# A graph network kernel: node and edge pipelines lag one step more, and target rows are carried on VectorE

## What was changed

Four things are done. (1) The node pipeline takes the statistics of the second tanh one step later (unit `s-4` instead of `s-3`), and what follows from them too; the store and the residual sum of a unit move along. (2) In the first edge pass the messages, the running sums, the targets' products and their tanh are made one step later, for unit `t-1` instead of `t`. (3) In the overlay stage the four gathers per step that GpSimd issued for the targets' rows of `h` are replaced by one plain load of four rows per partition, in descending order, and four multiply-adds per step on VectorE that carry a target's row down to all its edges; they alternate with the node pipeline's four last residual operations. (4) For that, the second edge pass writes zeros in place of `h` except for a target's last edge: one small product more per step goes into the negated mean, and one into the inverse root. The diff, cut to its core (`...` where lines are left out):

```diff
+            def load_rows(u):
...
+                if u.within(EU):
+                    if u.number == 0:
+                        sp.wait_ge(s_ends.sem, 64)
+                    if (u - R).exists:
+                        sp.wait_ge(back[(u - R).slot], back.upto(u - R, 32))
+                    n = G - 1 if u.number == 0 else G
+                    sp.dma_start(hd3[:, u.slot, 0:n, :], h_dst[0:ES, :].rearrange("(p t) d -> p t d", p=P)
+                                 [:, bass.ds(u.times(-G, T - G), n), :]).then_inc(rows_in[u.slot], 16)
+
             def store_overlay(u):
                 if u.within(EU):
-                    sp.wait_ge(hd3_got[u.slot], hd3_got.upto(u, 16 * G))
-                    sp.dma_start(edge_rows(hd_tab, u), hd3[:, u.slot]).then_inc(back[u.slot], 16)
+                    sp.wait_ge(s_hold.sem, s_hold.at(u.times(G, G - 1)))
+                    sp.dma_start(hd_tab[0:ES, :].rearrange("(p t) d -> p t d", p=P)[:, bass.ds(u.times(-G, T - G), G), :],
+                                 hd3[:, u.slot]).then_inc(back[u.slot], 16)
                     sp.wait_ge(hs3_laid[u.slot], hs3_laid.upto(u, 16 * G))
                     sp.dma_start(edge_rows(h_src, u), hs3[:, u.slot, :, 0:D]).then_inc(back[u.slot], 16)
...
-                store(sum_tab[0], sums, sum_stored, a, EU, s_sum, G)
-                store(x_dst, xd, xd_stored, a, EU + 1, s_bd)
+                store(sum_tab[0], sums, sum_stored, a - 1, EU, s_sum, G)
+                store(x_dst, xd, xd_stored, a - 1, EU + 1, s_bd)
                 store(z_src, edge.a1, zs_stored, a - 2, EU, edge.s_a1_std)
-                store(z_dst, ad, zd_stored, a - 2, EU + 1, s_zd)
+                store(z_dst, ad, zd_stored, a - 3, EU + 1, s_zd)
...
+                load_rows(c)
...
+                    gather(hd3[:, 0, G - 1, :], h_dst, idx[:, T - 1, 3:4], ROWS - 1, s_ends.sem)
+                    pool.wait_ge(s_ends.sem, 48)
+                    pool.wait_ge(s_rows_out.sem, 48)
+                    scatter(h_dst, idx_fix[:, 2:3], ends[:, 0, 0:D], ES - 1, s_ends.sem)
+                    pool.wait_ge(s_ends.sem, 64)
...
-                before_dmas(6, u)
-                for g in range(G):
-                    gather(hd3[:, u.slot, g, :], h_dst, ixr[:, u.slot, g, 3:4], ROWS - 1, hd3_got[u.slot])
...
-                if c is edge and t.within(n + 1):
-                    copy_ut(k, DA, s_udt, s_utd, t)
-                if c is node and (t - 4).within(n):
-                    if (t - 4 - R).exists:
-                        act.wait_ge(c.s_o.sem, c.s_o.upto(t - 4 - R))
-                    relu_x1(c, 0, G, t - 4, t)
+                if c is edge and (t - 1).within(n + 1):
+                    copy_ut(k, DA, s_udt, s_utd, t - 1)
...
-                if c is edge and t.within(n + 1):
-                    m = 1 if t.number == n else G
-                    pe.wait_ge(s_bd.sem, s_bd.upto(t))
-                    turn(bd[:, w], k, DA, s_udt, m)
+                d = t - 1
+                if c is edge and d.within(n + 1):
+                    m = 1 if d.number == n else G
+                    pe.wait_ge(s_bd.sem, s_bd.upto(d))
...
+                w, u = s.c % 2, s - 4
                 beside = u.within(NU)
                 series(s, 0)
+                if (s - S2 - 3).within(EU + 1):
+                    hide_mean(s - S2 - 3, w)
+                if (s - 6).within(NU):
+                    add_out(node, s - 6)
                 for g in range(G):
+                    series(s, 1 + g)
                     if beside:
                         scaled(node, u, 1, G, w, g)
-                    series(s, 1 + g)
-                if (u + 1).within(NU):
-                    add_be1(node, u + 1)
                 series(s, 5)
-                if (u - 2).within(NU):
-                    add_out(node, u - 2)
+                if (s - 2).within(NU):
+                    add_be1(node, s - 2)
                 series(s, 6)
 
             def deviation(c, w):
...
+            def hide_mean(u, w):
+
+                dve.tensor_tensor(held_mean[:, w, :], e2.nmean[0][:, w, G:2 * G], fct2[:, u.slot, :, 5],
+                                  ALU.mult).then_inc(s_heldm.sem, 1)
+
+            def hide_rows(u, w):
+
+                dve.wait_ge(s_heldm.sem, s_heldm.upto(u))
+                dve.tensor_tensor(held_rstd[:, w, :], e2.rstd[0][:, w, G:2 * G], fct2[:, u.slot, :, 5], ALU.mult)
+                dve.tensor_tensor(e2.nb[:, w, :], held_mean[:, w, :], e2.rstd[0][:, w, G:2 * G],
+                                  ALU.mult).then_inc(e2.s_nb.sem, 1)
+
+                if c is node and (u - R).exists:
...
+            def hold_link(u, g):
+
+                if u.number == 0 and g == G - 1:
+                    return
+                if u.number != 0 or g != G - 2:
+                    dve.wait_ge(s_hold.sem, s_hold.at(u.times(G, G - 2 - g)))
+                after = hd3[:, u.slot, g + 1, :] if g < G - 1 else hd3[:, (u - 1).slot, 0, :]
+                dve.scalar_tensor_tensor(out=hd3[:, u.slot, g, :], in0=after, scalar=fct3[:, u.c % 2, g, 6:7],
+                                         in1=hd3[:, u.slot, g, :], op0=ALU.mult, op1=ALU.add
+                                         ).then_inc(s_hold.sem, 1)
+
+            def hold_factors(u):
+
+                if u.within(EU):
+                    dve.tensor_copy(fct3[:, u.c % 2], fac[:, bass.ds(u.times(-G, T - G), G), :]).then_inc(s_cont.sem, 1)
+
+            def node_rows_and_hold(t, u, w):
+
+                c, v = node, t - 4
+                dve.wait_ge(c.s_z.sem, c.s_z.upto(v))
+                dve.wait_ge(c.s_xb.sem, c.s_xb.upto(v))
+                dve.wait_ge(s_cont.sem, s_cont.upto(u))
+                dve.wait_ge(rows_in[u.slot], rows_in.upto(u))
+                for g in range(G):
+                    i = residual_row(c, v, 1, G, w, g)
+                    if g == G - 1:
+                        i.then_inc(c.s_x1.sem, 1)
+                    hold_link(u, G - 1 - g)
...
-                u = t - 4 - c.late
+                u = t - 5
-                u = t - 3 - c.late
+                u = t - 4
-                    i = tile_stats(b + G, c.a2[:, u.c % c.a2.shape[1]], G)
+                    i = tile_stats(b + G, c.a2[:, u.slot], G)
-                if e1 and (t - 2).within(n + 1):
-                    dve.wait_ge(s_ad.sem, s_ad.upto(t - 2))
-                    i = tile_stats(b + 2 * G, ad[:, (t - 2).slot, :, 0:D], 1 if (t - 2).number == n else G)
+                if e1 and (t - 3).within(n + 1):
+                    dve.wait_ge(s_ad.sem, s_ad.upto(t - 3))
+                    i = tile_stats(b + 2 * G, ad[:, (t - 3).slot, :, 0:D], 1 if (t - 3).number == n else G)
...
-                if (t - 3).within(NU):
-                    apply_x1(c, t - 3, 1, G, w)
+                if (t - 5).within(NU):
+                    neg_mean(c, t - 5, w)
+                u = t - S3 - 1
+                if u.within(EU):
+                    node_rows_and_hold(t, u, w)
+                elif (t - 4).within(NU):
+                    apply_x1(c, t - 4, 1, G, w)
...
+                    dve.tensor_tensor(msg[:], c.u[:, k.c % 2, :, 0:D],
+                                      coef[:, k.c % 2, 0, :].unsqueeze(2).broadcast_to([P, G, D]), ALU.mult
+                                      ).then_inc(s_msg.sem, 1)
+                        dve.tensor_tensor(coef[:, w, 0, :], c.rstd[0][:, w, 0:G], fct[:, t.slot, :, 0], ALU.mult)
+                    dve.tensor_tensor(coef[:, w, 1, 0:m], c.rstd[0][:, w, 2 * G:2 * G + m], fct[:, t.slot, 0:m, 1],
+                d = t - 3
...
-                    dve.tensor_tensor(msg[:], c.u[:, w, :, 0:D],
-                                      coef[:, w, 0, :].unsqueeze(2).broadcast_to([P, G, D]), ALU.mult
-                                      ).then_inc(s_msg.sem, 1)
-                    if a1:
-                        add_be1(c, t - 2)
-                    dve.wait_ge(s_msg.sem, s_msg.upto(t))
-                    if (t - R).exists:
-                        dve.wait_ge(sum_stored[(t - R).slot], sum_stored.upto(t - R))
-                    dve.wait_ge(s_ud.sem, s_ud.upto(t))
+                if a1:
+                    add_be1(c, t - 2)
+                if k.within(n):
+                    dve.wait_ge(s_msg.sem, s_msg.upto(k))
+                    if (k - R).exists:
+                        dve.wait_ge(sum_stored[(k - R).slot], sum_stored.upto(k - R))
+                    dve.wait_ge(s_ud.sem, s_ud.upto(k))
-                        sum_link(sums, fct, msg, t, g, s_sum)
+                        sum_link(sums, fct, msg, k, g, s_sum)
-                        target_sum(t, g)
-                else:
-                    if a1:
-                        add_be1(c, t - 2)
```

More of the change, by code:

```diff
@@ L65 @@
 END3 = EU + 4
-STATS = NU + 4
+STATS = NU + 5
 LNS = 2 * (2 * G + 3 * G)
@@ L249, in build @@
         pay_fix = sb("pay_fix", [P, 2])
-        fac = sb("fac", [P, T, 5])
-        fac_fix = sb("fac_fix", [P, 5])
+        fac = sb("fac", [P, T, 7])
```

(159 more changed lines are left out.)

51 lines of the change are left out of this document (22 added, 29 removed).

## What the kernel has to compute

```python
def _layer(h, src, dst, norm, n_nodes, W, b, g, be):      # block 1 runs this twice (W0, W1)
    h = h @ W
    h = segment_sum(h[src] * norm[:, None], dst, n_nodes) + b     # the edges include a self loop per node
    h = jnp.tanh(h)
    h = (h - mean(h)) * rsqrt(var(h) + 1e-5)
    return h * g + be
h = relu(layernorm(x));  x = x + block1(h, edges)
h = relu(layernorm(x))                                            # block 2
c = concat([h[src], h[dst], edge_attr])
gated = sigmoid(c @ W_e + b_e) * softplus(c @ W_n + b_n)
x = x + h + segment_sum(gated, dst) / clip(edge_count, 1)
```

## Baseline

| what | value |
|---|---|
| median of 3 runs (lowest to highest) | 3075.44 us (3074.29 to 3075.82) |
| profiled execution, its own time | 3081.34 us |
| profiled execution, span | 3079.5 us |
| busy over the span: TensorE (PE), VectorE (DVE), ScalarE (ACT), GpSimd (POOL) | 65%, 77%, 64%, 45% |
| chain that ended last, by engine | PE 37%, DVE 32%, ACT 21%, issue 8% |
| first edge pass, 900 to 1000 us: busy us of PE, DVE, ACT, POOL; granted TensorE clock; DMA share | 74.38, 82.55, 76.41, 47.17; 0.50; 0.32 |
| overlay stage, 2300 to 2400 us, the same | 49.02, 58.48, 50.24, 75.78; 0.50; 0.43 |

### One profiled run, no edit

The page is one execution under the profiler, slowest core; times in us unless marked ns, Lnnn a source line. Parts: engine busy times, 40 slices in busy tenths (PEclk is TensorE's granted clock), DMA queues, the critical chain, the costliest instruction groups (busy, mean ns, idle before and its releaser), DMA issues.

```text
span 3079.5 us, 48254 instructions
## 1 busy us (share of the span) xinstructions
PE 1992.1 (65%) x8861; PEld 1788.3 (58%) x8861; DVE 2363.7 (77%) x10550; ACT 1985.2 (64%) x6192; POOL 1393.3 (45%) x1723
## 2 busy tenths in 40 slices
PE   3777477777777777566666666545544455468885
PEld 2666477766767776455555555444444444457674
DVE  6999788888888888689999999855555555556664
ACT  2888477787777777666666666655554555457775
POOL 0000445545544552034334444147777776026665
PEclk9887555555555555555555555555555555578887
DMA  4222233333333332234433443324444443046663
GB/s 155 81 85 70 56 84 101 107 95 110 98 93 93 105 103 85 71 93 128 128 120 115 127 127 115 95 68 112 109 111 105 103 111 98 29 123 167 159 161 98
DMA packets 393454, 322.74 MB, mean 105 GB/s; under 512 B 247698, under 2 KB 377517, under 8 KB 393121
## 3 DMA queue, kind: packets, MB, share of 16 engines
q1 hardware_dynamic: 355477, 278.95, 30.8%
q0 software_dynamic: 37792, 42.06, 6.7%
HBM read 182.09 MB, written 161.61 MB: 112 GB/s over the span
## 4 chain that ended last, share of the span: by engine, by line
PE 37%; DVE 32%; ACT 21%; issue 8%; SPq 0%; DVEq 0%; DMA 0%; POOL 0%; ACTq 0%; POOLq 0%
PE q L1006 24%; PE tp L1001 9%; DVE bn_all L1410 8%; ACT node_a L860 3%; DVE node_z L1487 3%; DVE sums L1519 2%; ACT node_u L878 2%; DVE power L1437 2%; ACT edge_h L867 2%; DVE node_o L1508 2%; ACT edge_u L878 2%; ACT ud L884 2%; PE q L1128 1%; DVE edge_x L1498 1%; DVE e_u L1702 1%
## 5 line engine op out<-in xcount | busy, mean ns | idle before, releaser
L1001 PE MATMUL tp<-ident,node_u 128*97 128x128 f32 x784 | 213.8, 423 | 838.1 <-DVE node_u L1462 543.5
L1001 PEld LDWEIGHTS tp<-ident,node_u 128*97 128x97 f32 x784 | 152.9, 259 | 883.3 <-issue 544.5
L855 ACT COPY ut<-tp 97x512 f32<-97x512 f32 (+1 forms) x590 | 339.8, 592 | 462.7 <-PE tp L1001 453.9
L1006 PE MATMUL q<-w,ut 97*128 97x96 f32 x2354 | 571.4, 421 | 62.5 <-ACT ut L855 53.1
L1006 PEld LDWEIGHTS q<-w,ut 97*128 97x128 f32 x2354 | 503.8, 316 | 130.6 <-ACT ut L855 107.8
L1410 DVE BATCH_NORM_STATS2 bn_all<-node_a 128x6 f32<-128x192 f32 x784 | 223.7, 348 | 357.3 <-ACT node_a L860 357.3
L860 ACT ACTIVATE node_a<-q,rstd_all 128x96 f32<-128x96 f32 x1568 | 400.9, 344 | 138.9 <-PE q L1006 138.7
L1006 PE MATMUL q<-w1n,ut 97*128 97x96 f32 x1960 | 448.0, 407 | 2.6 <-ACT ut L855 2.6
L1006 PEld LDWEIGHTS q<-w1n,ut 97*128 97x128 f32 x1960 | 428.7, 320 | 3.9 <-ACT ut L855 3.9
L878 ACT ACTIVATE node_u<-node_x,nmean_all 128x96 f32<-128x96 f32 x784 | 229.3, 369 | 196.9 <-DVE var_all L1419 196.6
L654 POOL DMA_INDIRECT zs<-z_dst,ixr x196 | 248.1, 1266 | 156.4 <-DMA zs<-z_src 92.1
(11 more groups left out here) (274 smaller groups left out, 4535.8 us busy)
## 6 DMA issues: line engine op xcount, KB each, us to landing
node_x<-in_x_dram SPq DMA_DIRECT2D x196, 192.0 KB, 2.5
out_dram<-node_o SPq DMA_DIRECT2D x196, 192.0 KB, 2.5
sum_tab<-sums SPq DMA_DIRECT2D x98, 192.0 KB, 1.9
hs<-h_src SPq DMA_DIRECT2D x98, 192.0 KB, 3.6
xd<-src_rows SPq DMA_DIRECT2D x25, 512.0 KB, 3.8
z_src<-edge_a SPq DMA_DIRECT2D x49, 196.0 KB, 2.5
z_dst<-ad SPq DMA_DIRECT2D x49, 196.0 KB, 2.6
zs<-z_src SPq DMA_DIRECT2D x49, 196.0 KB, 3.8
```

The lines of the kernel that those rows point to most:

```text
L855: nc.scalar.copy(ut[0:n, k, :], TPS[k][0:n, :]).then_inc(ready.sem, 1)
L1001: i = pe.transpose(TPS[k][0:n, g * P:(g + 1) * P], rows[:, g, :], ident[:, :])
L1006: i = pe.matmul(qv(k, g), ut[0:w.shape[0], k, g * P:(g + 1) * P], w[:, :], start=True, stop=True)
```

## Timing with the edit

New time over old: 0.9188, so faster.

The kernel went from 3075.26 us (median of 4 runs, 3074.29 to 3075.82) to 2824.44 us (median of 4 runs, 2823.75 to 2829.22): a ratio of 0.9188, 95% interval 0.9172 to 0.9204. The two profiled executions differ by 3079.5 - 2822.0 = 257.5 us of span.

What follows compares the result with a forecast made beforehand. The prediction took the overlay as bound by VectorE's loop of waits through the second tanh, with GpSimd nearly as long. Terms: 3075 - 192 (overlay to end) + 15 (second edge pass 8, opening and end 7) = 2898 us, range 2845 to 2960.

Steps and rivals of the forecast that it cites:

- the tanh's loop and GpSimd: Overlay stage: VectorE's 4.74 us wait for the second tanh and GpSimd's gathers are both limits of the 11.33 us step.
- What would be left: Overlay step after the change: VectorE's own work about 7.6 us, ScalarE and TensorE's order 7.9 us together.
- 8.2 us a step: Overlay to the end: about 62 steps at this length, each 3.1 us shorter, so 192 us go.
- the opening and the end: Overlay's opening gather and scatter and one step more at the end: may cost 7 us.
- the list of stages: Whole kernel: the change acts on three stages with different limits, the overlay and the first and second edge passes.
- the first edge pass would gain almost nothing: First edge pass: almost no gain expected, as TensorE waits 3.65 us for ScalarE's node relu, not for VectorE.
- the second edge pass 8 us more: Second edge pass: VectorE, 96.42 us busy in 100, gets two small products more, some 0.15 us in 54 steps.
- The forecast other side: Overlay: target rows' load lands late, VectorE and every step wait as before, 3100 us; slower had chance 0.03.

## Looking back

### Why the prediction was wrong

The main cause of the measured outcome: the overlay stage had two limits of nearly the same length, and the change took away both. One was a loop, in which VectorE waited for the second tanh of the step before (4.74 us in a step of 11.33) and TensorE for VectorE's inverse root. The other was GpSimd, whose eight gathers a step take 11.7 us on average when they alone set the pace. A step took 11.7 us with the lags kept and the gathers put back, once GpSimd set the pace; 11.29 us with the gathers out and the tanh wanted at once, as before; and 7.79 us with neither. In the 45 overlay steps from 143 to 188 the lags alone gained 7.5 us, in the first of these steps, which still took 7.8 us; the gathers taken out alone gained 1.4 us, and both together 158.6 us.

The whole times are 3078.62 us for the kernel before, 3003.77 us with the gathers put back and 3099.97 us with the node lag undone (one run each), and 2824.44 us with the change. They say it less plainly. Most of the 75 us that the lags gain without the gathers' removal lies outside these 45 steps, and the 21 us that the gathers' removal loses without the node lag lie in the second edge pass, mostly in idle time of VectorE whose cause stays open.

Point by point:

- That the tanh's loop and GpSimd bound the overlay together, and that cutting both was what paid, was right, and the two runs show it.
- What would be left was named rightly too: the order of ScalarE and TensorE, relu, transposes, products, tanh, put at 7.9 us (its rows add up to 1.17 + 6.67 = 7.84), and VectorE's own work at 7.6 us. The chain of the kernel after shows 7.81 us, and VectorE is busy 97.68% of 7.79 us, 7.6 us. But the prediction then took 8.2 us a step and gave no reason for the rest. Here the first step of the prediction failed, a term of the sum that was mis-sized: a step took 7.79 us over 45 steps, although VectorE is so nearly full, and in the last node steps, where VectorE has no links and idles 1.1 to 1.7 us, it took 7.8 us just the same. A step saved 3.54 us and not 3.1, and 0.44 times 62 steps is 27 us. From step 135 to the last node step 213 us were saved by the profiles, where 192 less 7 for the opening and the end, 185, were forecast. The 7 us were about right: 62 times 3.54 is 219, 6 more than were saved.
- The second step that failed was the list of stages: "The change acts on three stages", the overlay and the two edge passes. The node pipeline runs in every stage, so its lag acts wherever that loop was the longest, and the prediction left two such places out, with nothing for them in the sum. In the search (steps 0 to 26) a step fell from 10.5 to 9.7 us on average, 20 us in all; with the node lag alone undone the search takes 270.0 us, where it took 272.3 before and takes 252.8 with the change. Between the two edge passes, where steps of nodes alone lie, 11 us went, and with the node lag undone they are lost again (96.5 us for 8 steps, before 93.3, after 82.6). Together that is 31 us. In the kernel before VectorE waited for the second tanh in both places, 23.4 us in 8 waits between the passes, and in the search between 100 and 300 us as this line says (us in total, times, longest); in the kernel after it waited for it in neither.

```profile
DVE bn_all L1410 <- ACT node_a L860: 13.0, 19, 1.4
```

- By the profiles 80 us more went than were forecast: 28 from step 135 on, 31 in the two places left out, 5 in the second edge pass, and 6 at the opening of the first edge pass, 5 in it and 5 in the last stage. These last 16 are assigned to nothing by the runs beyond doubt; they are of the size by which these stretches differ between the runs. Neither of the two main errors alone would have put the time below the range: with 27 us more the sum is 2871 us, with 31 us more 2867, with both 2840, just below the end at 2845.
- That the first edge pass would gain almost nothing from its own lag was right: with that lag alone undone the kernel took 2827.45 us. A step of 18.2 us is an order of TensorE and ScalarE, and with the lag TensorE still waits 3.66 us for the relu, where it waited 3.65.
- For the second edge pass 8 us more were forecast, and 3 were measured; VectorE is the limit there in both kernels (96.42 and 97.65 us busy in 100).
- The forecast other side, a load of target rows that lands too late, did not come about: between 2030 and 2400 us of the kernel after VectorE waits for no load.

The Trainium skill ("Perfetto Trace Analysis", section Identifying the Most-Contended Engine) takes the engine with the highest occupancy as the bottleneck and has it optimized first. In this kernel's overlay the runs differ from that on both sides: before, GpSimd had the highest share (77.28 us in 100 between 2200 and 2300 us), and relieving it alone left the step at 11.29 us; after, VectorE has it with 97.68, the chain of the step holds no VectorE operation, and the last node steps, in which VectorE has less to do, are no shorter.

### What to carry to other kernels

When one engine idles and another is nearly full in the same stage, work out both step lengths, the loop of waits and the fullest queue, before trusting either: if they are about equal, a change that removes one is worth little alone, and only the pair can be judged. When a pipeline that runs through the whole kernel gets more slack, look for the wait that it removes in every stage and not only in the one where it was largest. And moving a wait of an engine that is off the chain, as in the first edge pass, only gives it another wait.

### What was not expected of the hardware

In the first edge pass a step is 18.2 us while the granted clock is 0.50, but single steps of 15 to 16 us stand among them, in the kernel before and after. Windows before and in one of them in the kernel after (PE, PEld, DVE, ACT, POOL busy us with counts, granted clock, DMA share, GB/s):

```profile
907.00:912.00 5.00, 4.95 (x23) 4.70 (x23) 4.90 (x29) 2.44 (x8) 3.02 (x4) 0.50 0.28 75
917.00:922.00 5.00, 4.16 (x18) 3.81 (x19) 5.00 (x23) 4.81 (x16) 3.56 (x5) 0.50 0.40 118
925.00:930.00 5.00, 3.71 (x30) 3.24 (x28) 4.90 (x26) 3.51 (x13) 3.23 (x4) 1.00 0.28 79
```

The clock went from 0.50 (1.2 GHz) to 1.00 (2.4 GHz). Before it rose TensorE was busy 4.95 us of the five from 907, idle 3.66 us before 917.27, and busy 4.16 us of the five from 917. The step whose later products ran at the upper level took 16.0 instead of 18.2 us, since TensorE is on that pass's chain. In the search of the kernel before the opposite was seen: steps of 10.3 us became 10.9 and 11.5 us where TensorE's second products took 1.92 instead of 1.06 us (clock 0.50 from 163 to 165 us, 1.00 from 184.5 to 186), and VectorE then waited 0.84 and 1.39 us for the tanh. In the kernel after these products still take 1.06 in one step and 1.91 us in another, but the steps there take 10.0 us with hardly an exception, since VectorE no longer stands behind that tanh.
